# Output projection on the values, second norm's statistics ahead of the scores, places read a period earlier

## The diff under test

`wvo` is applied to the normalised frames in s2 (`values`), and the result `xn_v` takes the place of `xn` in keys and retrieval. The retrieval writes frames by channels straight into the bank `P_O`, from which VectorE adds it to the residual; the copy `ret_t` and `project` are gone. On VectorE the addition, statistics, means and variance of s3 stand ahead of the reading of the scores of s4, and the second norm stands after `choose`. The reading of the places from `P_O` (`read_places`) moves from the next period to the end of the period in which TensorE makes them. GpSimd takes the second norm's power after 2 rows instead of 9.

```diff
-        xn = [sb(f"xn{u}", [L, TILES, C]) for u in range(2)]
+        xn = sb("xn", [C, TILES, C])
+        xn_v = [sb(f"xn_v{u}", [L, TILES, C]) for u in range(2)]
-        ret_t = sb("ret_t", [C, PTOK])
...
-                    send_rows(*s5, range(9))
+                    send_rows(*s5, range(2))
...
-                    send_rows(*s5, range(9, 11))
+                    send_rows(*s5, range(2, 11))
...
+                def save_values(b, v, used, o):
                     hf = HALVES[o]
-                    act.wait_ge(r_psum, 2 * b + o + 1)
-                    if positive(2 * b):
-                        act.wait_ge(o_psum, 2 * b)
-                    nc.scalar.copy(ret_t[:, hf * HTOK:(hf + 1) * HTOK], P_QR[:, 0:HTOK]).then_inc(ret_ready, 1)
+                    act.wait_ge(v_psum, 2 * b + o + 1)
+                    if positive(2 * b - 2):
+                        act.wait_ge(r_psum, 2 * b - 2)
+                    nc.scalar.copy(xn_v[v][:, hf * HT:(hf + 1) * HT, :].rearrange("p t c -> p (t c)"), P_QR[0:L, :]).then_inc(v_ready, 1)
...  ScalarE's order
-                if s3:
-                    save_ret(s3[0], 0)
                 if s2:
                     save_xn_t(*s2, 0)
                 if s1:
                     save_h(s1[0], 0)
-                if s3:
-                    save_ret(s3[0], 1)
                 if s4:
                     save_xn2_t(*s4, 0)
                 if s2:
                     save_xn_t(*s2, 1)
                 if s4:
                     save_xn2_t(*s4, 1)
+                if s2:
+                    save_values(*s2, 0)
+                if s4:
                     gates(s4[0], 0)
                 if s2:
+                    save_values(*s2, 1)
                     save_q(*s2, 0)
                     decay_keys(*s2)
...  VectorE's order
                     decay_queries(s3[0], s3[1], 1)
+                    add_half(s3[0], 0, P_O, r_psum, h2_ready)
                 if s4:
                     low_half(*s4)
                 if s5 and not last_batch(s5[0]):
                     send_places(*s5)
+                if s3:
+                    add_half(s3[0], 1, P_O, r_psum, h2_ready)
+                    stats2_of(s3[0])
+                    means2(s3[0])
+                    variance2(s3[0])
                 if s4:
                     read_scores(s4[0])
-                if s3:
-                    add_half(s3[0], 0, P_O, o_psum, h2_ready)
-                if s4:
                     best_scores(s4[0])
                     hidden(s4[0], 0)
                     choose(s4[0])
                 if s3:
-                    add_half(s3[0], 1, P_O, o_psum, h2_ready)
-                    stats2_of(s3[0])
+                    norm2(*s3)
                 if s4:
                     hidden(s4[0], 1)
-                if s3:
-                    means2(s3[0])
                 if s4 and last_batch(s4[0]):
                     first_rows(*s4)
+                    read_places(s4[0])
                     send_places(*s4)
                 if s2:
                     decay_queries(s2[0], s2[1], 0)
-                if s3:
-                    variance2(s3[0])
...
                 if s4 and not last_batch(s4[0]):
                     first_rows(*s4)
+                    read_places(s4[0])
                 if s1:
                     shift_of(s1[0])
-                if s3:
-                    norm2(*s3)
...  TensorE: the retrieval
-                    if o == 0:
-                        pe.wait_ge(q_ready, 2 * b + 2)
-                    if positive(2 * b + o):
-                        pe.wait_ge(ret_ready, 2 * b + o)
...
+                    if positive(2 * b + o):
+                        pe.wait_ge(h2_ready, 2 * b + o)
+                    if positive(b - 1):
+                        pe.wait_ge(place_read, b - 1)
...
-                        dst = P_QR[:, j * L:(j + 1) * L]
-                        last = nc.tensor.matmul(dst, xn[w][:, c, :], prob[w][:, tok], start=True, stop=(c == TILES - 1))
+                        dst = P_O[0:L, j * C:(j + 1) * C]
+                        last = nc.tensor.matmul(dst, prob[w][:, tok], xn_v[w][:, c, :], start=True, stop=(c == TILES - 1))
                         if c < TILES - 1:
-                            last = nc.tensor.matmul(dst, state[w][:, c, :], q_dec[w][:, tok], start=False, stop=True)
+                            last = nc.tensor.matmul(dst, q_dec[w][:, tok], state[w][:, c, :], start=False, stop=True)
...  TensorE: the projection
-                        last = nc.tensor.matmul(P_O[0:L, j * C:(j + 1) * C], ret_t[:, c * L:(c + 1) * L], wvo[:], start=True, stop=True)
-                    last.then_inc(o_psum, 1)
+                def values(b, v, used, o):
+                    pe.wait_ge(xn_t_ready, 2 * b + o + 1)
+                    if o:
+                        pe.wait_ge(v_ready, 2 * b + 1)
+                    elif positive(2 * b):
+                        pe.wait_ge(q_ready, 2 * b)
+                    for j in range(HT):
+                        c = HT * HALVES[o] + j
+                        last = nc.tensor.matmul(P_QR[0:L, j * C:(j + 1) * C], xn_t[v][:, c * L:(c + 1) * L], wvo[:], start=True, stop=True)
+                    last.then_inc(v_psum, 1)
...  TensorE: the queries
-                    if positive(2 * b):
-                        pe.wait_ge(ret_ready, 2 * b)
+                    pe.wait_ge(v_ready, 2 * b + 2)
...  TensorE's order
-                if s3:
-                    project(s3[0], 0)
+                if s2:
+                    values(*s2, 0)
                 if s4:
                     gate(s4[0])
                     expand(s4[0], 0)
+                if s2:
+                    values(*s2, 1)
                 if s1:
                     tokens(s1[0], 1)
-                if s3:
-                    project(s3[0], 1)
                 if s2:
                     queries(*s2, 0)
```

More of the change, by code:

```diff
@@ L192, in audio_tower @@
         bits_s = q_dec[0][0:L, 0:BITS * (L + 1)].rearrange("p (n c) -> p n c", n=BITS)
-        xg = [(x_in[0], x_in[1], ret_t)[n // 3][:, n % 3 * SUB * ROW:(n % 3 + 1) * SUB * ROW].rearrange("p (j w) -> p j w", w=ROW)
+        xg = [(x_in[0], x_in[1], xn[:].rearrange("p t c -> p (t c)"))[n // 3][:, n % 3 * SUB * ROW:(n % 3 + 1) * SUB * ROW].rearrange("p (j w) -> p j w", w=ROW)
               for n in range(RING)]
@@ L218, in audio_tower @@
         slot_past, slot_sum = ([bufs[g % 2][0:1].rearrange("p a b -> p (a b)")[:, 0:(b - a) * (hi - lo)].rearrange("p (t e) -> p t e", e=hi - lo)
-                                for g, (a, b, _, lo, hi) in enumerate(ranges)] for bufs in (xn, xn_dec))
+                                for g, (a, b, _, lo, hi) in enumerate(ranges)] for bufs in (xn_v, xn_dec))
         slot_expert, slot_start = (prob[0][0:1, n * TABLE:(n + 1) * TABLE] for n in range(2))
         slot_row, slot_w = (prob[1][0:1, n * TABLE:(n + 1) * TABLE].bitcast(I32) for n in range(2))
-        y_back = [[xn[0], xn[1]], [xn_dec[0], xn_dec[1]], [xn2, split[:].bitcast(F32)], [state[0], state[1]]]
+        y_back = [[xn_v[0], xn_v[1]], [xn_dec[0], xn_dec[1]], [xn2, split[:].bitcast(F32)], [state[0], state[1]]]
         ps = [ctx.enter_context(nc.psum_tensor(f"bank{i}", [C, 512], F32)) for i in range(8)]
@@ L247, in audio_tower @@
         s_psum, prob_ready = sem("s_psum"), sem("prob_ready")
-        r_psum, ret_ready = sem("r_psum"), sem("ret_ready")
-        o_psum, h2_ready = sem("o_psum"), sem("h2_ready")
+        v_psum, v_ready = sem("v_psum"), sem("v_ready")
+        r_psum, h2_ready = sem("r_psum"), sem("h2_ready")
         stat2_done, mean2_done, ve2_done, rstd2_ready = sem("stat2_done"), sem("mean2_done"), sem("ve2_done"), sem("rstd2_ready")
@@ L551, in save_xn_t @@
                     nc.scalar.copy(xn_t[v][:, hf * HTOK:(hf + 1) * HTOK], P_S[:, 0:HTOK]).then_inc(xn_t_ready, 1)
-                def save_ret(b, o):
+                def save_values(b, v, used, o):
                     hf = HALVES[o]
-                    act.wait_ge(r_psum, 2 * b + o + 1)
-                    if positive(2 * b):
-                        act.wait_ge(o_psum, 2 * b)
-                    nc.scalar.copy(ret_t[:, hf * HTOK:(hf + 1) * HTOK], P_QR[:, 0:HTOK]).then_inc(ret_ready, 1)
+                    act.wait_ge(v_psum, 2 * b + o + 1)
+                    if positive(2 * b - 2):
+                        act.wait_ge(r_psum, 2 * b - 2)
+                    nc.scalar.copy(xn_v[v][:, hf * HT:(hf + 1) * HT, :].rearrange("p t c -> p (t c)"), P_QR[0:L, :]).then_inc(v_ready, 1)
                 def save_q(b, v, used, o):
@@ L599, in norm1 @@
                     act.wait_ge(shift1_ready, b + 1)
-                    if positive(2 * b - 2):
-                        act.wait_ge(r_psum, 2 * b - 2)
+                    if positive(2 * b):
+                        act.wait_ge(xn_t_psum, 2 * b)
+                        act.wait_ge(xn_dec_ready, b)
                     act.sem_inc(passed_act, 1)
                     for t in range(TILES):
```

(42 more changed lines are left out.)

## The computation

```python
h = mdct_frames(x)                                   # 16 x 939 x 128
n = layernorm(h)
scores = (n @ q_w) @ (n @ k_w).T * decay_weights     # strictly causal, decay^(distance - 1)
h = h + (scores @ (n @ v_w)) @ o_w.T * out_scale
n = layernorm(h)
shared = silu(n @ sw1) * (n @ sw3) @ sw2
s = n @ gate_w.T;  idx = top_k(s + biases, 2);  p = sigmoid(top_k(s, 2)); p = p / sum(p)
h = h + shared + sum over the two experts of p * expert(n)
```

## Where the time went without the edit

| | before |
|---|---|
| median of 3 runs | 892.0 us (891.29 to 892.73) |
| the profiled execution, time / span of its records | 895.2 us / 893.3 us |
| TensorE (PE) matmuls busy | 769.7 us (86%) |
| VectorE (DVE) busy | 598.8 us (67%) |
| GpSimd (POOL) busy | 567.3 us (64%) |
| ScalarE (ACT) busy | 441.8 us (49%) |
| mean granted TensorE clock | 0.950 |

### Profiler output for the unedited kernel

One profiled execution on the slowest core, in us unless ns is written; L12 is line 12 of the kernel. 1 busy time (PEld: TensorE's weight loads), 2 busy tenths in 40 slices (PEclk: granted clock), 3 DMA queues, 4 the chain that ended last, 5 costly groups with the idle time before them and its releaser, 6 DMA issues. The chain is left out here.

```text
span 893.3 us, 22654 instructions
## 1 busy us (share of the span) xinstructions
PE 769.7 (86%) x6614; PEld 662.1 (74%) x6615; DVE 598.8 (67%) x2363; ACT 441.8 (49%) x711; POOL 567.3 (64%) x554
## 2 busy tenths in 40 slices
PE   4589999999999989999886649999999989999880
PEld 4477787778877777778765428998989978888770
DVE  5367778876797768777977485555545556666654
ACT  1555667655755665566654413444444434444330
POOL 2111466766576566666675777777777777776771
PEclk9899999998999988999999669999999999999995
DMA  7000111221121211411111152333333378889886
GB/s 274 23 23 24 49 35 54 64 60 46 39 63 55 58 32 54 101 37 31 37 42 31 44 146 74 108 104 104 102 109 105 102 187 226 221 230 223 215 174 172
DMA packets 104380, 86.59 MB, mean 97 GB/s; under 512 B 12790, under 2 KB 94116, under 8 KB 104055
## 3 DMA queue, kind: packets, MB, share of 16 engines
q1 hardware_dynamic: 81328, 47.53, 21.8%
q0 software_dynamic: 16192, 31.30, 11.9%
q10 hardware_dynamic: 6791, 6.99, 2.4%
HBM read 44.78 MB, written 42.32 MB: 98 GB/s over the span
## 5 line engine op out<-in xcount | busy, mean ns | idle before, releaser
L465 POOL DMA_INDIRECT routed<-rows,dst x256 | 261.7, 1022 | 136.9 <-issue 135.1
L505 POOL DMA_INDIRECT results<-state,x_in x190 | 189.0, 995 | 65.3 <-issue 51.6
L676 ACT COPY q_t<-bank 128x512 f16<-128x512 f16 x125 | 73.2, 586 | 185.5 <-PE bank L1343 182.7
L1103 PE MATMUL bank<-q_t,w_h 128*128 128x256 f16 x500 | 138.6, 277 | 0.5 <-ACT q_t L676 0.5
L1105 PE MATMUL bank<-q_t,w_l 128*128 128x256 f16 x500 | 138.2, 276 | 0.0
L1104 PE MATMUL bank<-q_t,w_h 128*128 128x256 f16 x500 | 138.1, 276 | 0.0
L1061 DVE TENSOR_TENSOR xn_t<-q_dec,bank 128x512 f32<-128x512 f32 x62 | 42.6, 686 | 62.6 <-ACT q_dec L683 60.3
L1061 DVE TENSOR_TENSOR q_dec<-q_t,bank 128x512 f32<-128x512 f32 x63 | 43.2, 686 | 49.7 <-ACT q_t L683 49.5
L1072 DVE TENSOR_SCALAR state<-bank,x_in 128x128 f32<-128x128 f32 x190 | 57.9, 346 | 22.4 <-PE bank L1365 10.0
L505 POOL DMA_INDIRECT results<-state,ret_t x60 | 58.3, 972 | 20.0 <-issue 16.5
L1365 PE MATMUL bank<-w_s,q_dec 128*128 x504 | 67.8, 278 | 2.6 <-DVE q_dec L1061 2.6
(11 more groups left out here) (160 smaller groups left out, 1911.4 us busy)
## 6 DMA issues: line engine op xcount, KB each, us to landing
x_in<-routed SPq DMA_DIRECT2D x95, 132.0 KB, 2.2
x_in<-x_t SPq DMA_DIRECT2D x16, 480.5 KB, 3.6
xn<-results SPq DMA_DIRECT2D x15, 420.0 KB
xn_dec<-results SPq DMA_DIRECT2D x14, 420.0 KB
out<-resid SPq DMA_DIRECT2D x10, 420.0 KB
routed<-rows,dst POOLq DMA_INDIRECT x256
ret_t<-routed SPq DMA_DIRECT2D x30, 132.0 KB
results<-state,x_in POOLq DMA_INDIRECT x190, 2.9
```

The source lines that it names most:

```text
L465: nc.gpsimd.indirect_dma_start(routed, bass.IndirectOffsetOnAxis(dst[v][:, n:n + 1], 0), rows[v][:, k, j, :], None, bounds_check=ROWS - 1, ...
L505: nc.gpsimd.indirect_dma_start(results, bass.IndirectOffsetOnAxis(xg[v][:, j, C:C + 1].bitcast(I32), 0), y_s[v % YS][:, j, :], None, bound ...
L676: nc.scalar.copy(xg_t[v % 2], P_T[v % 2][:].bitcast(F16)[:, 0:2 * R].rearrange("p (h r) -> p h r", h=2)).then_inc(xg_t_ready, 1)
L1103: nc.tensor.matmul(to, w_high, x[:, 0, :], start=True, stop=False)
```

## A guess before measuring

TensorE was taken to set the first stage's pace, busy 26.32 of 28.04 us per batch. Terms of -5 us (periods), -1.3 us (drain) and +1 us (filling) took 892.0 to about 886.7 us, range 881.5 to 892.0 us.

## Timing with the edit

The kernel now needs 1.1% less time.

The changed kernel takes 884.06 us (median of 5 runs, 883.36 to 886.07) beside 892.0 us; the ratio is 0.9886 with a 95% interval of 0.985 to 0.9923. It is 1.1% faster.

What follows compares the result with a forecast made beforehand.

Steps and rivals of the forecast that it cites:

- the sum of -5.3 us: Whole kernel: -5 us from full periods, -1.3 us from the drain, +1 us in the filling, from 892.0 us.
- 0.4 us was forecast: First stage, each of some 12 full periods: about 0.4 us less from two shorter TensorE waits, 5 us in all.
- TensorE's work stays, zero for the swapped operands: First stage: eight projection matmuls per half batch become eight on the values; swapping the retrieval's 120- and 128-column operands counts zero.
- VectorE sooner at the gated products, 0.22 us: First stage: VectorE reaches the later gated products about 0.7 us sooner, so TensorE's 0.22 us wait for one goes.
- The missing ScalarE copy of the retrieved half, 0.2 us at the transposes of the second norm: Without that copy, the next ScalarE copy starts about 0.2 us sooner, shortening TensorE's 0.76 us wait.
- Drain, 1.3 us, from the wait for the decayed queries: Pipeline's drain: TensorE's 1.33 us wait for the decayed queries, caused by late VectorE, should go; about 1.3 us less.
- Filling, 1 us more: Pipeline's filling: the values and their two copies stand ahead of the first batch's queries; about 1 us more.
- The other side, 0.7 us per period from the shared bank and the queries' wait for the copies: Waits cost 0.7 us in each of 12 periods and the 0.4 us fail: about 900 us; slower had chance 0.12.

## Review

### Why the prediction was right, and where it was not

The time of 884.06 us lies in the range of 881.5 to 892.0 us, on the side that was forecast. That the sum of -5.3 us came as near to the measured -7.9 us as it did is in part luck, as errors of its terms cancel: a full period gained 0.94 us where 0.4 us was forecast, the filling lost 5.6 us where 1 us was forecast, and periods at the loop's edge gained next to nothing.

**Main cause.** The gain comes from VectorE's new order in the first stage, and the projection on the values is only its condition. With the projection on the values but VectorE's statistics and second norm at their old places, the kernel took 904.01 us, 1.0% more than before, with full periods of 28.08 us beside 28.04 us. Statistics ahead of the scores brought the period to 27.48 us and the kernel to 893.48 us; the second norm behind the choice of the experts brought the rest, 27.10 us and 882.31 us on the same chip. Not all of these 22 us is shown to be the order's: in the traces (903.7 and 881.7 us) 14.7 us lie between the second and the last batch's queries, and 7.4 us in the filling, the drain and the second stage, where the granted clock was lower in the slower run (0.86 beside 0.91 in the filling). The new order without the projection on the values took 943.26 us, since VectorE then waits for the projections (2.42 us and 1.35 us).

Point by point:

- *TensorE's work stays, zero for the swapped operands.* Right: 6614 matmuls before and after, and the part of the period in which no VectorE wait lies takes 17.90 us before and 17.84 us after.
- *VectorE sooner at the gated products, 0.22 us.* The mechanism was right, the term mis-sized. The 0.22 us were read in the last period ahead of the loop; inside the loop every second period had waited 0.5 us. VectorE now reaches that product 0.6 to 0.9 us earlier in the period (0.7 us was forecast). The wait for it is gone, and with it delays that the profile does not list as waits: from the shared expert's first contraction to the last column's end TensorE saved 0.82 us (4.62 to 3.80 us). 0.54 us of that came with the statistics' move, together with GpSimd's earlier power.
- *The missing ScalarE copy of the retrieved half, 0.2 us at the transposes of the second norm.* This step failed. TensorE waits there 0.76 us after the change as before. ScalarE was idle for 1.19 us ahead of the copy and gained nothing, because the copy begins 0.18 us after the transposes that feed it, and began 0.17 us after them before. The old copy ended just as its successor could begin; I read back-to-back rows as a delay without adding up the end of the input.
- *Drain, 1.3 us, from the wait for the decayed queries.* This step failed too: it named the wrong wait. The 1.33 us wait for the decayed queries became a wait of 1.63 us for the addition of the first retrieved half. The drain was shorter all the same, by 2.1 us in one trace of the changed kernel and 0.8 us in another (77.29 us to 75.15 and 76.45 us).
- *Filling, 1 us more.* Right in sign, mis-sized: 5.6 us up to the second batch's queries. The values of the first batch take 4.5 us, because their matmuls run at a granted clock of 0.50 (1.91 us and 2.03 us for eight, beside 1.04 us and 1.10 us at 1.00 in the next batch), and TensorE waits 0.77 us for the copy between the halves with nothing to cover it. The second batch brings the other 1.2 us.
- *The other side, 0.7 us per period from the shared bank and the queries' wait for the copies.* The queries wait for a copy (0.77 us) only at the last batch. The retrieval does wait for VectorE's addition when the second norm stands last (0.54 us instead of 0.41 us between the transposes and the second half), but the moved second norm takes this wait away.
- *Not in the prediction: the loop's edge.* Every second period the engines start a new round. At full clock such periods take 28.2 to 28.7 us in the changed kernel (up to 30.2 us in its second trace), beside 27.1 us; before, two of them took 28.1 and 28.4 us beside 28.04 us. So about 1 us of each such period's gain is given back. VectorE's first addition of the new round comes 3.1 us after its last small operation of the old one, instead of 2.4 us, and TensorE waits 0.6 to 1.1 us for it. VectorE's idle time there rose from 0.2 us to 2.9 us, as the second norm no longer fills it; but the norm's place does not explain the longer edges, as with the second norm put back last they took 28.8 to 29.2 us.

### What to carry to other kernels

When a period is bound by one engine, ask of each other engine at which moment of the period it is late and where it stands idle; moving the statistics (about 2.5 us) into the hole and the second norm (2.1 us) away from the end of the period shortened a full period here from 28.08 to 27.10 us and the kernel from 904 to 882 us, though it removed no work. A change of algebra, here a projection moved ahead of a sum, can be worth its own cost (1% here) only because it makes that move possible, so look for both together. Work that is added where a pipeline fills is to be priced at the clock granted there: here 0.50, at which eight matmuls took 1.9 to 2.0 us instead of 1.0 to 1.1 us. Before a copy is counted as removable delay, compare its successor's start with the end of the successor's input, not with the end of the copy.

### What the runs showed of the hardware that was not expected

At the loop's edge VectorE's next addition begins 2.4 to 3.9 us after the last small operation of the round, whether or not the second norm (2.15 us) runs in between. In a period of the kernel before without an edge it began 2.13 us after it, directly behind the norm. VectorE's timeline in the changed kernel, and the answer of the DMA view for the same 3.2 us (queue: packets, MB, share of 16 engines):

```profile
256.10 0.15 DVE L928 SCALAR_TENSOR_TENSOR shift<-mv,rstd 120x8 f32<-120x8 f32 x1
259.18 0.69 DVE L773 TENSOR_TENSOR resid<-bank,resid 120x512 f32 x1 [2.93 <-issue]
```

```profile
q14 instruction: 1, 0.01, 1.1%
```

and in the run with the second norm put back to the end:

```profile
262.28 2.15 DVE L937 TENSOR_SCALAR xn<-resid,mv,rstd 120x128 f32 x8
266.13 0.69 DVE L773 TENSOR_TENSOR resid<-bank,resid 120x512 f32 x1 [1.70 <-issue]
```

TensorE then waits for that addition (0.82 us and 1.68 us at these edges), as the frames of the next batch need its bank. The idle time of 2.93 us holds one packet of the instruction queue. The Trainium skill, page "Runtime: NRT & Kernel Launch", section "Instruction fetch mechanics", says that a taken branch to a target outside the instruction window makes the sequencer fetch the page by DMA before it goes on; the packet agrees with that, but whose instructions it carried no run here shows. I expected the 2.15 us of the second norm to cover this start. They did not: the next round's first operation came 3.9 us after the shift instead of 3.1 us. Moving the reading of the places behind the edge brought VectorE's start forward to 2.3 us at two edges and 3.0 us at two, but TensorE then waited for that reading. In the kernel before the start took 2.4 us at a full-clock edge, and moving that reading to the end of the period made it 3.4 us. Yet it took 3.1 to 3.4 us too in the kernel before with VectorE's new order, where the reading had not been moved. So what sets this start stays open.
